# Graph attention: the product of h with the self-loop row on GpSimd instead of VectorE

### What does this kernel compute?

```python
h = relu(_ln(x @ W1 + b1, g1, bt1))
ef = concatenate([h[row], h[col]], axis=1)
edge_weights = sigmoid(relu(ef @ We1 + be1) @ We2 + be2)[:, 0]
aggr = segment_sum(edge_weights[:, None] * h[row], col)
gate = sigmoid(concatenate([h, aggr], axis=-1) @ Wg + bg)
h_new = gate * aggr + (1.0 - gate) * h
x = _layernorm(x + _ln(h_new, g2, bt2))
```

### What was edited?

`keep` becomes a step of GpSimd, first in its list, with lag AHEAD + 1 = 4; VectorE's `keep`, with lag AHEAD + 3 = 6, goes. Its waits stay as they were.

```diff
--- before.py
+++ after.py
@@ -1790,6 +1790,15 @@
                                                 in_offset=bass.IndirectOffsetOnAxis(ap=slot_src[:, at:at + 1], axis=0),
                                                 bounds_check=units * UNIT - 1, oob_is_err=False).then_inc(rows_loaded[s.slot], 16)
 
+                def keep(s):
+
+                    pool.wait_ge(keep_loaded[s.slot % BATCH], (batch(s) + 1) * 16)
+                    pool.wait_ge(hT_loaded[s.slot], (s.lap + 1) * 16)
+                    if late(s, 2):
+                        pool.wait_ge(changeT_ready, s.u - 1)
+                    pool.sem_inc(passed, 1)
+                    pool.tensor_tensor(kept[:, s.slot % 2], hT_in[:, s.slot], keep_in[:, s.slot % BATCH], ALU.mult).then_inc(kept_ready, 1)
+
                 def scale(s):
                     b = s.slot % 2
                     pool.wait_ge(n1_ready, s.u + 1)
@@ -1800,7 +1809,7 @@
 
                 with pool.If(k["is_regular"]):
                     pool.wait_ge(rows_clear, 1)
-                    over_units(pool, units, [(1, gather), (AHEAD + 15, scale)], RING)
+                    over_units(pool, units, [(AHEAD + 1, keep), (1, gather), (AHEAD + 15, scale)], RING)
 
             @block.tensor
             def _(pe):
@@ -1974,14 +1983,6 @@
                         last = dve.scalar_tensor_tensor(weighted[:, b, c, :], k["lane"][:], k["slot_rel"][:, bass.ds(s.u * CHUNKS + c, 1)],
                                                         weight[:, b, c:c + 1].to_broadcast([P, P]), ALU.is_equal, ALU.mult)
                     last.then_inc(weighted_ready, 1)
-
-                def keep(s):
-
-                    dve.wait_ge(keep_loaded[s.slot % BATCH], (batch(s) + 1) * 16)
-                    dve.wait_ge(hT_loaded[s.slot], (s.lap + 1) * 16)
-                    if late(s, 2):
-                        dve.wait_ge(changeT_ready, s.u - 1)
-                    dve.tensor_tensor(kept[:, s.slot % 2], hT_in[:, s.slot], keep_in[:, s.slot % BATCH], ALU.mult).then_inc(kept_ready, 1)
 
                 def differ(s):
                     dve.wait_ge(sum_product, s.u + 1)
@@ -2100,7 +2101,7 @@
                     dve.wait_ge(cleared, 1)
                     over_units(dve, units, [(0, copy_slots)] + delayed(AHEAD, [
                         (9, ends_batch(total), NEXT), (10, refine(3), NEXT), (4, differ), (9, ends_batch(square), NEXT), (10, refine(4), NEXT),
-                        (0, picks), (9, ends_batch(widen), NEXT), (10, refine(5), NEXT), (3, keep), (9, ends_batch(halve), NEXT),
+                        (0, picks), (9, ends_batch(widen), NEXT), (10, refine(5), NEXT), (9, ends_batch(halve), NEXT),
                         (10, refine(6), NEXT), (3, weigh_hot), (9, ends_batch(estimate), NEXT), (10, refine(7), NEXT), (6, multiply),
                         (9, refine(0), NEXT), (10, refine(8), NEXT), (6, mix), (9, refine(1), NEXT), (10, refine(9), NEXT),
                         (16, residual), (9, refine(2), NEXT), (10, refine(10), NEXT), (16, measure2), (10, refine(11), NEXT),
```

### What does the profiler show before the change?

One profiled execution on the slowest core, in us unless ns is written; L12 is line 12 of the kernel. 1 busy time (PEld: TensorE's weight loads), 2 busy tenths in 40 slices (PEclk: granted clock), 3 DMA queues, 4 the chain that ended last, 5 costly groups with the idle time before them and its releaser, 6 DMA issues. The chain is left out here.

```text
span 3920.6 us, 88822 instructions
## 1 busy us (share of the span) xinstructions
PE 3201.3 (82%) x20610; PEld 2464.5 (63%) x20610; DVE 3213.0 (82%) x10124; ACT 2434.3 (62%) x5010; POOL 2472.7 (63%) x2399
## 2 busy tenths in 40 slices
PE   0011113999999996899999999999999999999993
PEld 0011112777777774788888887677777777777772
DVE  3877775777676676888888885599999999999997
ACT  0025564444444443788888887367887778878787
POOL 3014444777777773778787875576666676667662
PEclk9999999999999997999999999999999999999996
DMA  2037775555555554788888885667777777777773
GB/s 58 4 121 258 260 262 178 155 151 151 154 151 152 152 151 149 262 297 298 295 300 295 299 296 209 202 195 233 231 233 227 231 234 231 232 229 230 231 229 116
DMA packets 463553, 817.56 MB, mean 209 GB/s; under 512 B 67930, under 2 KB 95320, under 8 KB 463340
## 3 DMA queue, kind: packets, MB, share of 16 engines
q1 hardware_dynamic: 423900, 762.39, 58.4%
q0 software_dynamic: 38752, 53.67, 6.6%
q10 hardware_dynamic: 800, 0.40, 0.0%
HBM read 532.71 MB, written 308.98 MB: 215 GB/s over the span
## 5 line engine op out<-in xcount | busy, mean ns | idle before, releaser
L1789 POOL DMA_INDIRECT att_rows<-h,att_slot_src x588 | 700.9, 1192 | 217.9 <-issue 140.6
L1075 POOL DMA_INDIRECT conv_rows<-messages,conv_slot_src x588 | 638.3, 1086 | 219.5 <-issue 163.5
L1798 POOL TENSOR_TENSOR att_scaled<-att_n1n,k_g_row 128x512 f32<-128x512 f32 x196 | 251.2, 1281 | 290.6 <-ACT att_n1n L1917 275.0
L1134 ACT ACTIVATE conv_o_out<-conv_o_ps,k_conv_b 128x512 f32<-128x512 f32 x196 | 134.7, 687 | 476.0 <-PE conv_o_ps L1103 476.0
L795 POOL TENSOR_SCALAR msg_y_out<-msg_x_in,msg_inverse,msg_offset 128x128 f32<-128x128 f32 x196 | 163.8, 850 | 374.5 <-DVE msg_offset L757 374.5
L1917 ACT ACTIVATE att_n1n<-att_n,att_small,att_guess 128x128 f32<-128x128 f32 x784 | 339.7, 484 | 2.7 <-DVE att_small L2092 2.7
L1930 ACT ACTIVATE att_out_sb<-att_n,att_small,att_guess 128x128 f32<-128x128 f32 x784 | 338.8, 486 | 1.2 <-DVE att_small L2092 1.1
L1024 DVE SCALAR_TENSOR_TENSOR conv_s_in<-conv_y_in,conv_sum_ps 128x512 f32<-128x512 f32 x196 | 134.7, 687 | 243.3 <-DMA conv_y_in<-messages 243.3
L811 PE MATMUL msg_edges<-msg_ones,msg_hot 96*128 96x1 bf16 x588 | 46.9, 172 | 326.4 <-DVE msg_hot L738 326.4
L1392 POOL TENSOR_SCALAR emb_x_out<-emb_mixed,emb_small 128x128 f32<-128x128 f32 x392 | 223.3, 578 | 135.4 <-DVE emb_small L1356 135.4
L1401 POOL TENSOR_TENSOR emb_x_biased<-emb_x_out,k_bt_row 128x512 f32<-128x512 f32 x196 | 249.3, 1272 | 71.8 <-DVE emb_x_out L1365 70.3
(11 more groups left out here) (218 smaller groups left out, 10300.5 us busy)
## 6 DMA issues: line engine op xcount, KB each, us to landing
msg_x_in<-in_x SPq DMA_DIRECT2D x49, 1024.0 KB, 7.2
messages<-msg_y_out SPq DMA_DIRECT2D x49, 1024.0 KB, 5.1
conv_y_in<-messages SPq DMA_DIRECT2D x196, 256.0 KB
outT<-conv_o_out SPq DMA_DIRECT2D x196, 256.0 KB, 2.1
emb_x_in<-in_x SPq DMA_DIRECT2D x196, 256.0 KB, 2.8
emb_o_in<-outT SPq DMA_DIRECT2D x196, 256.0 KB, 2.9
x<-emb_x_biased SPq DMA_DIRECT2D x196, 256.0 KB
h<-emb_h_out SPq DMA_DIRECT2D x196, 256.0 KB, 2.1
```

The source lines that it names most:

```text
L1075: pool.indirect_dma_start(out=rows[:, s.slot, t, :], out_offset=None, in_=y, in_offset=bass.IndirectOffsetOnAxis(ap=slot_src[:, s.slot, t: ...
L1789: pool.indirect_dma_start(out=rows[:, s.slot, c, :], out_offset=None, in_=h, in_offset=bass.IndirectOffsetOnAxis(ap=slot_src[:, at:at + 1] ...
L1798: pool.tensor_tensor(scaled[:, b], n1n[:, b], k["g2_row"][:].unsqueeze(1).to_broadcast([P, TILES, D]), ALU.mult).then_inc(scaled_ready, 1)
```

### What were the times without the change?

| | |
|---|---|
| time before, median of 3 | 3923.36 us (3922.83 to 3925.7) |
| profiled execution | 3922.36 us, span 3920.6 us |
| TensorE busy over the span | 3201.3 us (82%) |
| VectorE busy | 3213.0 us (82%) |
| GpSimd busy | 2472.7 us (63%) |
| ScalarE busy | 2434.3 us (62%) |

### What was expected?

The prediction took TensorE as the old limit and a closed VectorE-GpSimd line as the new one: 10.7 us a unit against 7.09, over 182 iterations 657 us more, so about 4580 us, range 4490 to 4670.

### Faster or slower?

Run time went up by 17.1%.

The changed kernel took 4592.16 us (median of 4 runs, 4590.94 to 4595.69) against 3923.1 us before: ratio 1.1705, interval 1.1685 to 1.1726. It is 669 us slower.

The account below looks back on a forecast made before the run.

Parts of the forecast that it names:

- a wait that closes a line of work between two engines: Last stage: differ, keep, gathers, scale, residual, measures and next differ run in one line, 10.7 us a unit against 7.09.
- What bounds the kernel before: Last stage: TensorE is the limit, busy 398.28 of 400 us; taking 0.68 us from VectorE brings a few us at most.
- The sum per unit: Closed line: keep 1.29, gathers 4.5 and 0.3 around, scale 1.29, residual to next differ 2.95, rest 0.4: 10.7 us.
- The line is closed in 182 iterations: Iterations of the last stage having both keep and scale; 182 x 3.6 = 657 us of loss.
- The weaker rival: GpSimd's load alone: idle 1.16 us ahead of scale, given 1.29 plus gaps; a tenth or two per unit, near 3950 us.
- The strongest way to end not slower: Keep's wait is already met when GpSimd reaches it, and GpSimd's slack takes the product: 3918 us.

### Why was the prediction right, and what it had too small?

The forecast was 4580 us, range 4490 to 4670; measured were 4592.16 us.

**The cause of the loss is a wait that closes a line of work between two engines: right.** The forecast named this line: before it forms the product (keep), ahead of its gathers, GpSimd waits for a subtraction (differ) that VectorE makes one iteration later. In that same iteration VectorE needs another product of GpSimd (scale), which GpSimd forms behind keep and three gathers, for an addition (residual). The wait alone, put into the old kernel with no work moved, cost 459 us (4382.6 against 3923.47). The product on GpSimd one iteration later, same work and same buffers, gave back 430 us of the 669 (4162.39 us); four buffers in place of two gave back 403 us (4189.22 us). In the changed kernel VectorE waited for scale in 179 units, 579.9 us in all. An extra product of 1.04 us on GpSimd, with no such wait, made the old kernel only 61 us slower (3985.23 us).

**What bounds the kernel before: not tested.** The forecast took TensorE for the limit, busy 398 of 400 us, so that the 0.68 us taken from VectorE could bring a few us at most. No run took the product away alone.

**The sum per unit: right in total, by errors of opposite sign.** Forecast were 10.7 us a unit, measured 10.87. That they nearly cancel is luck:
- Keep takes a median of 1.42 us, forecast 1.29.
- From keep's end to scale's start 4.25 us passed in the unit shown, 4.09 of them gathers and the gaps between them. Forecast were 4.5, and 0.3 around them: 0.55 us too much.
- From residual to the end of the next differ it was 2.96 us, forecast 2.95.
- Left out was an idle time of 2.7 us at the head of VectorE's loop, once in eight units: 0.34 us a unit, 52.1 us over the stage. The small operations and hand-overs, put at 0.4, are then some 0.6 us (0.30 for the two hand-overs; an estimate from what is left of 10.87).

**The line is closed in 182 iterations: right.** 182 x (10.87 - 7.09) = 688 us against 669 us measured.

**The weaker rival, GpSimd's load without the line, was mis-sized.** It was put near 3950 us, a tenth or two of a microsecond per unit. With the product one iteration later, where VectorE no longer waits for scale, the kernel took 4162.39 us. Two terms were missing:
- 71 us were the idle time at the head of VectorE's loop. With a tiny product in the place of the one taken away, the loop had its old length, the instruction queue fell from 162 to 68 packets, and the same kernel took 4091.11 us.
- 167 us are VectorE's instructions held by GpSimd's products. The prediction counted what the product costs GpSimd, not what it costs VectorE. In that kernel VectorE was busy 393 of 400 us at 8.01 us a unit, 7.87 us a unit, against 7.01 before, with 0.53 us less to do: 7.87 - (7.01 - 0.53) = 1.39 us more per unit. Added up group by group, the instructions that take longer give some 1.3 us of it, most in one comparison of 128x384 (0.57 us before, 1.10 us now); 0.27 us are the tiny product's own. The step from 7.09 to 8.01 us, 0.92 us over some 182 units, is the 167 us.

What a product on GpSimd costs VectorE depends on what it falls on. The extra product of 1.04 us in the old kernel fell in part on the batch statistics, which are not held; VectorE was busy 395.51 of 400 us at 7.43 us a unit, 7.35 us against 7.01, so 0.34 us more. The moved product still starts right behind differ in 38 of 50 units of the kernel with the tiny product, where VectorE's next instructions read two tiles in SBUF.

The Trainium skill, page "SBUF — State Buffer", section "SBUF: two separate sides", says that VectorE and GpSimd share a pair of ports that one instruction holds for its whole duration, when VectorE's has two inputs in SBUF or runs in a two-port mode; the other engine is blocked until it ends. The trace agrees: that comparison, of two SBUF inputs, takes 0.546 us (median) and took 2.95 us across two GpSimd products of 1.28 us. The batch statistics, with one input, and differ, with one input in PSUM, were not held: in the kernel before, 410 of the former lay wholly inside a GpSimd product, with a median of 276 ns as outside, and 26 of the latter, with 669 ns against 674 outside.

The kernel before showed it already. In the stretch from 3100 to 3500 us the small subtraction of the norm (L2043) has a mean of 1274 ns, while a product of the same size (L2082) took 180 ns; the subtraction at 3208.96 us started under scale's 1.29 us. A product on GpSimd had to be priced on both engines.

```profile
L2043 DVE TENSOR_TENSOR att_small<-att_stats 128x32 f32<-128x32 f32 x14 | 17.8, 1274 | 0.0
...
L2082 DVE TENSOR_TENSOR att_guess<-att_guess 128x32 f32<-128x32 f32 x43 | 7.7, 180 | 0.0
```

**The strongest way to end not slower**, that keep's wait is already met when GpSimd reaches it, did not come: GpSimd waited for differ 192 times, 722.2 us in all.

### What carries over to other kernels?

When a step moves to another engine, write down for each of its waits in which iteration the awaited step runs, and what that engine awaits in the same iteration. If the two close a line that is longer than the old period, its length is the new one, however idle both engines look: here it was 10.87 us with VectorE 62% and GpSimd 56% busy. One iteration of lag, or two more buffers, opened it here. Then price the step on the engine it left as well: GpSimd's products held those instructions of VectorE that read two tiles in SBUF, and the price depends on which of them it falls on.

### What did the runs show of the hardware that was not expected?

- Shortening a loop body can cost time: 71 us here, with keep one iteration later (4162.39 against 4091.11 us with a tiny product in the free place). With one step less in VectorE's loop of eight units, VectorE stood idle 2.7 us at the loop's head (3.8 us in the version with keep one iteration later), and the instruction queue moved 162 packets, 1.33 MB. With the old number of instructions it moved 67 or 68 packets, 0.55 or 0.56 MB, and the idle time was absent. The Trainium skill, page "Runtime: NRT & Kernel Launch", section "Instruction fetch mechanics", says that a taken branch to a target outside the window of instructions on hand forces a load before the engine goes on; the extra packets and the place of the idle time agree. Whether the loop's length or its place in the program decides was not tried.
- A gather's time goes with what VectorE runs beside it. In the changed kernel 198 of the 588 gathers overlap no VectorE instruction with two inputs in SBUF: their median is 1.00 us, the longest 1.04 us, where others take up to 1.44 us. With the tiny product in VectorE's loop, 95 gathers overlap five or more such instructions, with a median of 2.18 us. These gathers lie in the closed line. All 588 together took 727.8 us with the tiny product and 666.3 us without; the 61.5 us are the 52 us of idle time that went and the 10 us by which the kernel was slower (4602.02 against 4592.16 us). No run changed the gathers alone.
- With the wait alone in the old kernel, the first gather behind it started 0.98 us after the awaited instruction had ended; in the changed kernel a product started 0.18 us after it.
